# Layer 1's edges: gates and edge weights spread over the partitions by TensorE

**Trace summary.** One profiled execution on the slowest core, in us unless ns is written; L12 is line 12 of the kernel. 1 busy time (PEld: TensorE's weight loads), 2 busy tenths in 40 slices (PEclk: granted clock), 3 DMA queues, 4 the chain that ended last, 5 costly groups with the idle time before them and its releaser, 6 DMA issues. The chain is left out here.

```text
span 3300.0 us, 47177 instructions
## 1 busy us (share of the span) xinstructions
PE 2141.0 (65%) x10749; PEld 1586.4 (48%) x10749; DVE 1920.0 (58%) x7271; ACT 1758.6 (53%) x3730; POOL 1894.5 (57%) x1837
## 2 busy tenths in 40 slices
PE   4677663555563344444299999478888885666665
PEld 3444442555553233222288788355555553434443
DVE  3444446655553666556388889655555553655554
ACT  3444441000000677666488889467777774544443
POOL 6777771666665777777500000276666652777776
PEclk9999999777777555555599999799999997888888
DMA  5555550433343888878454445344444442222221
GB/s 185 182 184 189 189 182 28 55 52 52 52 54 46 274 270 261 253 253 252 142 180 174 169 173 180 110 131 149 151 152 150 150 135 82 64 68 71 73 74 45
DMA packets 224903, 465.31 MB, mean 141 GB/s; under 512 B 44066, under 2 KB 100047, under 8 KB 224809
## 3 DMA queue, kind: packets, MB, share of 16 engines
q1 hardware_dynamic: 146408, 354.88, 31.5%
q0 software_dynamic: 78400, 109.47, 15.6%
HBM read 276.14 MB, written 195.89 MB: 143 GB/s over the span
## 5 line engine op out<-in xcount | busy, mean ns | idle before, releaser
L1382 POOL DMA_INDIRECT m_xg<-table,m_from_i x392 | 375.9, 959 | 248.4 <-DVE m_from_i L1399 134.3
L334 POOL DMA_INDIRECT a_xg<-in_x,a_cur x392 | 370.9, 946 | 126.8 <-issue 106.4
L643 POOL DMA_INDIRECT agg<-b_tot,b_idx x196 | 313.6, 1600 | 219.5 <-DMA agg<-b_tot,b_idx 114.3
L696 PE MATMUL bank<-b_msg,b_same 128*128 128x128 f32 x1568 | 275.0, 357 | 209.3 <-DVEq L663 209.3
L696 PEld LDWEIGHTS bank<-b_msg,b_same 128*128 128x128 f32 x1568 | 266.0, 269 | 218.2 <-issue 116.2
L398 ACT ACTIVATE a_hs<-a_xg,a_ln_nmr,a_ln_y 128x128 f32<-128x128 f32 x392 | 156.0, 480 | 252.0 <-DVE a_ln_nmr L98 252.0
L686 ACT ACTIVATE b_tot<-bank 128x512 f32<-128x512 f32 x49 | 29.3, 597 | 473.1 <-DMA agg<-b_tot,b_idx 370.0
L1635 POOL DMA_INDIRECT n_xg<-table,n_from_i x196 | 187.6, 957 | 129.1 <-DVE n_from_i L1666 70.6
L1103 POOL COPY d_z<-d_ag 128x8 f32<-128x8 f32 x49 | 9.9, 201 | 437.0 <-DMA table<-d_z 416.7
L810 POOL DMA_INDIRECT agg<-e_res,e_to_i x196 | 216.0, 1102 | 68.5 <-issue 55.2
L800 POOL DMA_INDIRECT e_ga<-agg,e_from_i x196 | 216.0, 1102 | 60.2 <-issue 57.8
(11 more groups left out here) (303 smaller groups left out, 6438.9 us busy)
## 6 DMA issues: line engine op xcount, KB each, us to landing
agg<-a_zeros SPq DMA_DIRECT2D x49, 528.0 KB
d_ag<-agg SPq DMA_DIRECT2D x49, 528.0 KB, 5.3
table<-d_z SPq DMA_DIRECT2D x49, 528.0 KB, 3.0
m_nx<-table SPq DMA_DIRECT2D x49, 528.0 KB, 3.7
agg<-a_zeros SPq DMA_DIRECT2D x49, 512.0 KB
e_na<-agg SPq DMA_DIRECT2D x49, 512.0 KB, 7.4
x<-e_na SPq DMA_DIRECT2D x49, 512.0 KB, 6.6
d_x<-x SPq DMA_DIRECT2D x49, 512.0 KB, 4.5
```

What stands on the lines that cost most here:

```text
L334: pool.indirect_dma_start(out=xg[b][:, k, :], out_offset=None, in_=a["x"][:, :], in_offset=bass.IndirectOffsetOnAxis(ap=cur[b][:, k:k + 1] ...
L643: pool.indirect_dma_start(out=agg0[:, :], out_offset=bass.IndirectOffsetOnAxis(ap=idx[b][:, k:k + 1], axis=0), in_=tot[b][:, k, :], in_off ...
L696: last = pe.matmul(bank[b][0:P, o * D:(o + 1) * D], same[b][:, k, o * P:(o + 1) * P], msg[b][:, k, :], start=(k == 0), stop=(k == K - 1))
L1382: pool.indirect_dma_start(out=xg[b][:, k, :], out_offset=None, in_=x2[0:N, :], in_offset=bass.IndirectOffsetOnAxis(ap=from_i[b][:, k:k + 1 ...
```

**Old kernel.**

- median of 3 runs: 3304.05 us (3299.6 to 3306.23)
- profiled execution: 3301.81 us, span 3300.0 us
- busy in the span: PE 2141.0, PEld 1586.4, DVE 1920.0, ACT 1758.6, POOL 1894.5 us
- the edge stage, 1300 to 1400 us: PE 44.05, PEld 28.50, DVE 60.80, ACT 67.59, POOL 78.67 us busy; granted clock 0.54; DMA share 0.82, 252 GB/s

**Task.**

```python
e_h = silu(edge_attr @ edge_W1 + edge_b1)
e_w = sigmoid(e_h @ edge_W2 + edge_b2)               # one weight per edge
x_agg = silu(x[src] @ agg_W + agg_b) * e_w
out = segment_sum(x_agg, dst, num_segments=n)
cnt = segment_sum(ones, dst, num_segments=n)
out = out / maximum(cnt, 1.0)[:, None]
```

**Modification.** The keys and weights are loaded once, with one group on each partition (49 rows of 512). At the start VectorE compares each key with the one before it (`same_r`, 0 or 1 in bf16) and splits each fp32 weight into three bf16 parts, two of them stacked in one operand. Per group, three bf16 matmuls with a broadcast column of an identity (`hot`) copy the group's row to all partitions in PSUM: two add up the weights in banks 4 and 5, one gives the gates in banks 6 and 7. VectorE copies the gates to SBUF and multiplies by the weights straight from PSUM. The two broadcast loads per group and their tiles are gone.

```diff
--- before.py
+++ after.py
@@ -713,8 +713,11 @@
         w, wa, bias = t_("w", [D, D]), t_("wa", [D, D]), t_("bias", [D, 1])
         from_i = [t_(f"from_i{b}", [P, K], I32) for b in ring]
         to_i = [t_(f"to_i{b}", [P, K], I32) for b in ring]
-        keyrow = [t_(f"keyrow{b}", [P, GC + 1], I32) for b in two]
-        wb = [t_(f"wb{b}", [P, GC]) for b in two]
+        H = 64
+        key_r, before_r = t_("key_r", [EG, GC], I32), t_("before_r", [EG, GC], I32)
+        same_r, hot = t_("same_r", [2 * H, GC], BF16), t_("hot", [2 * H, EG], BF16)
+        w_r, w_part = t_("w_r", [2 * H, GC]), t_("w_part", [2 * H, GC])
+        w_high, w_low, w_low2 = t_("w_high", [2 * H, GC], BF16), t_("w_low", [EG, GC], BF16), t_("w_low2", [2 * H, GC], BF16)
         ga, xr = ([t_(f"{n}{b}", [P, K, D]) for b in ring] for n in ("ga", "xr"))
         na, nx = ([t_(f"{n}{b}", [P, 2 * K, D]) for b in ring] for n in ("na", "nx"))
         ln = [Stats(t_, f"ln{b}", K) for b in two]
@@ -725,7 +728,8 @@
         gathered = [sem(f"e_gathered{b}", pool=True) for b in ring]
         written = [sem(f"e_written{b}", pool=True) for b in three]
         rows_in, nodes_in, nodes_out = ([sem(f"e_{n}{b}") for b in ring] for n in ("rows_in", "nodes_in", "nodes_out"))
-        keys_in, weights_in = ([sem(f"e_{n}{b}") for b in two] for n in ("keys_in", "weights_in"))
+        keys_in, weights_in, split_s, same_made, w_spread, same_spread = (
+            sem("e_" + n) for n in ("keys_in", "weights_in", "split_s", "same_made", "w_spread", "same_spread"))
         consts, from_set, to_set, gated, gelued, added, step_s, stats, relued, turned, evac, prod, silued, weighed, scanned, back, results = (
             sem("e_" + n) for n in ("consts", "from_set", "to_set", "gated", "gelued", "added", "step", "stats", "relued", "turned", "evac",
                                     "prod", "silued", "weighed", "scanned", "back", "results"))
@@ -751,22 +755,11 @@
                     wait(sp, relued, j - R + 1)
                     sp.dma_start(xr[b][:, :, :], xs[ds(j * GC, GC), :].rearrange("(k p) d -> p k d", p=P)).then_inc(rows_in[b], 16)
 
-                def load_keys(j, b):
-                    wait(sp, gated, j - 1)
-                    sp.sem_inc(passed, 1)
-                    sp.dma_start(keyrow[b % 2][:, :], a["dst_row"][ds(j * GC, GC + 1)].rearrange("(o e) -> o e", o=1)
-                                 .broadcast_to([P, GC + 1])).then_inc(keys_in[b % 2], 16)
-                    wait(sp, weighed, j - 1)
-                    sp.dma_start(wb[b % 2][:, :], wrow[ds(j * GC, GC)].rearrange("(o e) -> o e", o=1)
-                                 .broadcast_to([P, GC])).then_inc(weights_in[b % 2], 16)
-
                 def store_nodes(j, b):
                     sp.wait_ge(nsums, j + 1)
                     sp.dma_start(rows8(x1, j), na[b][:, :, :]).then_inc(nodes_out[b], 16)
 
                 def group(j, b, i):
-                    if there(j + 1, EG):
-                        load_keys(j + 1, b + 1)
                     if there(j + B, EG):
                         load_rows(j + B, (b + B) % R)
                     if there(j - 1, EG):
@@ -781,7 +774,10 @@
                 sp.dma_start(bias[:, :], a["L1_gnn_agg_b"].rearrange("(d o) -> d o", o=1)).then_inc(consts, 16)
                 for b in range(B):
                     load_rows(b, b)
-                load_keys(0, 0)
+                sp.dma_start(key_r[:, :], a["dst_row"][1:EP + 1].rearrange("(j e) -> j e", e=GC)).then_inc(keys_in, 16)
+                sp.dma_start(before_r[:, :], a["dst_row"][0:EP].rearrange("(j e) -> j e", e=GC)).then_inc(keys_in, 16)
+                for p in (0, H):
+                    sp.dma_start(w_r[p:p + EG, :], wrow.rearrange("(j e) -> j e", e=GC)).then_inc(weights_in, 16)
                 for b in range(B):
                     load_nodes(b, b)
                 over(sp, EG, R, B, group)
@@ -836,14 +832,32 @@
                 def set_from(j, b):
                     dve.tensor_copy(from_i[b][:, :], src_t[:, ds(j * K, K)]).then_inc(from_set, 1)
 
+                def split_weights():
+                    step = Steps(dve, split_s, 0, None)
+                    step(dve.memset(hot[:, :], 0.0))
+                    for t in (w_high, w_low2, same_r):
+                        step(dve.memset(t[:, :], 0.0))
+                    for p in (0, H):
+                        dve.tensor_copy(hot[p:p + EG, :], ident[p:p + EG, p:p + EG])
+                    dve.wait_ge(keys_in, 32)
+                    dve.tensor_tensor(same_r[0:EG, :], key_r[:, :], before_r[:, :], ALU.is_equal)
+                    dve.wait_ge(weights_in, 32)
+                    for p in (0, H):
+                        step(dve.tensor_copy(w_high[p:p + EG, :], w_r[p:p + EG, :]))
+                    for p in (0, H):
+                        step(dve.tensor_tensor(w_part[p:p + EG, :], w_r[p:p + EG, :], w_high[p:p + EG, :], ALU.subtract))
+                    step(dve.tensor_copy(w_high[H:H + EG, :], w_part[H:H + EG, :]))
+                    step(dve.tensor_copy(w_low[:, :], w_part[0:EG, :]))
+                    step(dve.tensor_tensor(w_part[0:EG, :], w_part[0:EG, :], w_low[:, :], ALU.subtract))
+                    dve.tensor_copy(w_low2[0:EG, :], w_part[0:EG, :]).then_inc(same_made, 1)
+
                 def set_to(j, b, i):
                     wait(dve, written[b % S], 64 * (2 * i + b // S - 1))
                     dve.tensor_copy(to_i[b][:, :], end_t[:, ds(j * K, K)]).then_inc(to_set, 1)
 
                 def gate(j, b, i):
-                    dve.wait_ge(keys_in[b % 2], 16 * (R // 2 * i + b // 2 + 1))
-                    k = keyrow[b % 2]
-                    dve.tensor_tensor(gates[:, ds(j * GC, GC)], k[:, 1:GC + 1], k[:, 0:GC], ALU.is_equal).then_inc(gated, 1)
+                    dve.wait_ge(same_spread, j + 1)
+                    dve.tensor_copy(gates[:, ds(j * GC, GC)], bank[6 + b % 2][:, 0:GC]).then_inc(gated, 1)
 
                 def add(j, b, i):
                     dve.wait_ge(rows_in[b], 16 * (i + 1))
@@ -866,9 +880,9 @@
                     dve.tensor_tensor(flat(na[b]), flat(na[b]), flat(nx[b]), ALU.add).then_inc(nsums, 1)
 
                 def weigh(j, b, i):
-                    dve.wait_ge(weights_in[b % 2], 16 * (R // 2 * i + b // 2 + 1))
+                    dve.wait_ge(w_spread, j + 1)
                     dve.wait_ge(silued, j + 1)
-                    dve.tensor_tensor(mt[b % 2][:, :], mt[b % 2][:, :], wb[b % 2][:, :], ALU.mult).then_inc(weighed, 1)
+                    dve.tensor_tensor(mt[b % 2][:, :], bank[4 + b % 2][:, 0:GC], mt[b % 2][:, :], ALU.mult).then_inc(weighed, 1)
 
                 def scan(j, b):
                     dve.wait_ge(weighed, j + 1)
@@ -896,6 +910,7 @@
 
                 for b in ring:
                     set_from(b, b)
+                split_weights()
                 for j in range(3):
                     add(j, j, 0)
                     set_from(j + R, j)
@@ -983,6 +998,13 @@
                         last = pe.matmul(bank[2 + b % 2][:, k * D:(k + 1) * D], run[b % 2][:, k * P:(k + 1) * P], wa[:, :], start=True, stop=True)
                     last.then_inc(back, 1)
 
+                def spread(j, b):
+                    wait(pe, weighed, j - 1)
+                    pe.matmul(bank[4 + b % 2][:, 0:GC], hot[:, ds(j, 1)].broadcast_to([2 * H, P]), w_high[:, :], start=True, stop=False)
+                    pe.matmul(bank[4 + b % 2][:, 0:GC], hot[:, ds(j, 1)].broadcast_to([2 * H, P]), w_low2[:, :], start=False, stop=True).then_inc(w_spread, 1)
+                    wait(pe, gated, j - 1)
+                    pe.matmul(bank[6 + b % 2][:, 0:GC], hot[:, ds(j, 1)].broadcast_to([2 * H, P]), same_r[:, :], start=True, stop=True).then_inc(same_spread, 1)
+
                 def group(j, b, i):
                     if there(j + 1, EG):
                         product(j + 1, (b + 1) % R)
@@ -990,11 +1012,15 @@
                         turn_back(j - 1, (b - 1) % R)
                     if there(j + 2, EG):
                         turn(j + 2, (b + 2) % R)
+                    if there(j + 1, EG):
+                        spread(j + 1, (b + 1) % R)
 
                 pe.wait_ge(consts, 48)
                 turn(0, 0)
                 product(0, 0)
                 turn(1, 1)
+                pe.wait_ge(same_made, 1)
+                spread(0, 0)
                 over(pe, EG, R, 2, group)
                 turn_back(EG - 1, (EG - 1) % R)
 
```

**Estimate beforehand.** GpSimd, running without a break in layer 1's edge stage, was taken as the bound. Two fifths of at most 56 us, 22 us, would come back, with TensorE's added work inside slack, giving 3282 us, range 3256 to 3309.

**Outcome.** About level: a run takes 0.35% more time than it did.

The changed kernel takes 3312.36 us (median of 11 runs, 3308.56 to 3318.41), against 3300.92 us for the kernel before (11 runs, 3299.05 to 3306.23). The ratio is 1.0035, with a 95% interval of 1.0026 to 1.0044: it is slower by 11.4 us. The profiled execution took 3310.09 us, span 3308.3 us, 8.3 us more than the span before.

The account below looks back on a forecast made before the run.

Parts of the forecast that it names:

- forecast gain: Layer-1 edge stage: without the broadcast loads, GpSimd's indirect transfers get shorter; 22 us taken of at most 56 us.
- crowded DMA queues: Layer-1 edge stage: traffic holds up GpSimd's transfers, read from 143 ns difference to layer 2's gathers, 392 x 0.143 = 56 us.
- The feared cost on TensorE: Layer-1 edge stage: three added bf16 matmuls, 1.15 us; about 0.5 us delays the product, expected to fit in ScalarE's slack.
- way to a slower kernel: Edge stage: GpSimd's long instructions stay, TensorE's doubled 0.5 us stretches groups, 20 us, 3324 us; slower by over 0.2%: chance 0.14.

**Why the prediction was wrong.**

The prediction was 3282 us, between 3256 and 3309; the kernel took 3312.36 us, 11.4 us more than before.

**The main cause of the loss is not in the stage that was changed.** The change makes VectorE's instruction stream 13 instructions longer ahead of the loop of layer 1's node stage. This loop stalls each time VectorE jumps back to its start: the three stalls took 3.89, 4.79 and 4.19 us before and 6.21, 6.00 and 6.18 us after, 5.5 us more, and ScalarE and TensorE wait behind VectorE there. The node stage grew from 442.1 to 447.8 us. The prediction looked at the edge stage alone and had no term for this. With 13 idle increments put into the kernel before, and nothing of the change, the stalls were 6.03, 6.62 and 6.64 us and the kernel 6.8 us slower (ratio 1.0024, 1.0015 to 1.0033). With 243 more increments in the changed kernel, so that the loop stands 256 instructions later than originally, the stalls were 3.98, 3.98 and 4.09 us and the kernel took 3304.31 us, 8 us less. That the dependence is on the place in the stream is shown.

**The stall is a wait for instructions, and the 13 instructions add a second one.** In all 21 jumps of the seven profiles VectorE stops for 3.6 to 4.5 us right behind the jump, and a packet of a queue that the profile calls "instruction" begins 1.8 to 2.7 us into that stop. A second packet follows about 2.4 us behind the first. With the loop at its old place, or 256 instructions on, VectorE runs on meanwhile (12 jumps); with the loop 13 instructions later it executes two instructions and stops for another 2.2 to 2.5 us (all nine jumps). The Trainium skill (Runtime: NRT & Kernel Launch, section Instruction fetch mechanics) says that instructions are fetched in blocks of 256, two of which are held, and that a taken branch out of those held stalls the engine. The packets at the jumps agree with the stall. Their size does not, and here the measurement decides: they hold 8,192 bytes, and deeper in the loop VectorE executed only 121 to 135 instructions from one packet to the next. A second stop behind two instructions fits a block that ends there, and that ended 13 instructions later before; where the blocks end is not in the traces.

**The failed step of the forecast gain: GpSimd's long transfers were put down to crowded DMA queues.** The prediction rightly said that GpSimd paces the edge stage with eight indirect transfers per group, and that it gains only if these get shorter. It compared 1102 ns here with 959 ns in layer 2, called the 143 ns a matter of traffic, and took back 22 us of 56. The traffic did fall, from a DMA share of 0.82 to 0.66, and the transfers cost 432.5 us in all, against 432.0 us before. With the bytes of the two loads alone taken out of the kernel before (share 0.62), the time was 3300.03 us, ratio 1.0001. The term was nothing, not 22 us.

**What makes them long is VectorE.** In 450 us of the kernel before, taking each gather's excess over 0.94 us and each write's over 0.98 us, 47 us of excess stood in 317 transfers. Of this 24.5 us fell on the 33 that began under the 128x1024 sum of the node rows with over 0.15 us of it left, 14.7 us on the 41 that began under the scan, 5.4 us on the 28 under the weighing and the comparison of keys (each of these operations reads two SBUF operands), and 1.6 us on the 132 that began while VectorE ran nothing. With that sum cut to four elements in the changed kernel, at the same traffic, the transfers fell to 984 and 1006 ns and the kernel to 3279.57 us, 32.8 us less. The gathers of layer 2, which the prediction compared with, met this less often: only 23 of those 392 took over 0.15 us longer than 0.94 us, all under an addition of two SBUF tiles, and the four that began under its scan, which reads one operand from PSUM, took no longer. The Trainium skill (SBUF — State Buffer, section SBUF: two separate sides) says that VectorE and GpSimd share a pair of SBUF ports under an exclusive lock, which a VectorE operation with two SBUF inputs takes against a GpSimd operation that reads SBUF. The trace agrees: 32 of the 33 transfers were long (by over 0.15 us), and all 41 under the scan.

**Why even the removed conflicts brought nothing.** The change moves one operand of the weighing, and the source of the gates, to PSUM; in 450 us of the changed kernel none of the 24 transfers that began under these two was long. So about 5 us of excess went away. But 41 transfers instead of 33 now began under the sum with over 0.15 us of it left, and their excess rose from 24.5 to 30.6 us, under the scan from 14.7 to 16.5 us. That is as one expects where GpSimd issues without a break, and a transfer that is no longer held up earlier runs into the next operation; no run tested this by itself.

**The feared cost on TensorE was small.** The prediction's way to a slower kernel was right in its first half, that GpSimd's long transfers come from something else and stay. It came out on the right side by luck: the loss was to come from TensorE's three matmuls, priced at 0.38 us each, which would stretch the group by 0.4 us, 20 us in all. They took 0.62 to 0.63 us, but the edge stage went only from 559.2 to 560.3 us, and ScalarE's waits for the product behind them did not grow (33.0 to 31.6 us in 450 us).

**What stays open.** With the node loop at its old place the changed kernel is still 3.7 us slower than before (ratio 1.0011, 1.0001 to 1.0021). With 63 increments more in TensorE's stream the kernel before lost nothing (ratio 1.0001), but the change moves TensorE's loops further than that. With VectorE's loop put back, the edge stage of the changed kernel was 561.6 us long, 2.4 us more than before, which may be a part; but it was also 560.9 us in the kernel before with the bytes of the loads taken out, which was not slower. This was not separated.

**What to carry to other kernels.**

Before a transfer issued by GpSimd is called slow for its traffic, look at what VectorE ran when it began; where GpSimd issues without a break, here an operation of VectorE on two SBUF tiles that is about as long as GpSimd's own rhythm (1.22 us and about 1.4 us) caught one transfer in nearly every group, and with two shorter ones removed the long ones caught more. A change of well under one per cent should be looked up stage by stage, untouched stages too: thirteen instructions in one engine's stream cost 6.8 us in a loop far behind them, so compare variants with the loops at the same place before judging a small change.

**What the runs showed of the hardware that was not expected.**

- The stall at a loop's jump back depends on where the loop stands in the stream: about 4 us or about 6.3 us per pass for the same loop of 351 executed instructions, in seven profiles (four at the old place or 256 instructions on, three 13 instructions on). The packets of the instruction queue in the trace tell the two apart: one or two of them are waited for.
- VectorE's operations with an operand in PSUM (the multiplication by the weights, 692 ns, and the copy of the gates, 674 ns) left GpSimd's transfers alone (0 of 24 long), those with two SBUF operands did not, unless less than about 0.16 us of the operation was left.
- TensorE's granted clock rose from 0.56 to 0.67 on the mean of the 450 us (1.0 being the 2.4 GHz level and 0.5 the 1.2 GHz one) when its busy time rose from 204 to 236 us, and the fp32 product of 512 columns in the same stage went from 1140 to 1039 ns on average; the edge stage did not get shorter by it.
